# Retention block with FFN on one core: norm outputs split to fp16 in token order and turned by transposing DMAs instead of TensorE

**Trace summary.** How to read it: one execution, slowest core, us unless ns; L and a number is a source line. 1 busy time by engine, 2 the same in 40 slices (tenths; PEclk the granted TensorE clock), 3 DMA queues, 4 the chain that set the end, 5 groups by cost and what they waited for, 6 DMA issues and landing times.

```text
span 239.9 us, 6757 instructions
## 1 busy us (share of the span) xinstructions
PE 197.8 (82%) x2747; PEld 144.2 (60%) x2747; DVE 163.8 (68%) x386; ACT 114.9 (48%) x315; POOL 115.2 (48%) x177
## 2 busy tenths in 40 slices
PE   0389988889989999999999999999995884664440
PEld 0345854665856787778777876877684663443320
DVE  2896683475778588878877876788767697456232
ACT  2358756446176827673675463264435524403300
POOL 0101542027307902991699079626804946915753
PEclk9999999999999999999999999999999998559555
DMA  6980351100200020002500050005003203202022
GB/s 171 362 268 31 98 169 33 59 3 0 90 3 0 4 90 3 0 5 90 157 20 3 3 178 0 3 4 175 3 3 100 78 3 96 81 3 81 7 87 87
DMA packets 15439, 15.90 MB, mean 66 GB/s; under 512 B 688, under 2 KB 14768, under 8 KB 15408
## 3 DMA queue, kind: packets, MB, share of 16 engines
q1 hardware_dynamic: 15408, 15.47, 20.0%
HBM read 11.27 MB, written 4.19 MB: 64 GB/s over the span
## 4 chain that ended last, share of the span: by engine, by line
PE 75%; DVE 12%; issue 3%; ACT 3%; POOL 2%; DMA 2%; POOLq 1%; SPq 0%; DVEq 0%
PE ps L273 19%; PE ps L373 10%; PE ps L294 9%; PE ps L320 8%; PE ps L342 7%; PE ps L399 5%; PE ps L336 5%; PE ps L306 3%; PE ps L385 3%; PE ps L265 2%; DMA wn<-wq 2%; DVE probs L526 2%; PE ps L360 2%; DVE yl L581 2%; DVE f L619 1%
## 5 line engine op out<-in xcount | busy, mean ns | idle before, releaser
L273 PE MATMUL ps<-xh,w16T 128*128 128x512 f16 x128 | 44.2, 389 | 3.0 <-ACT ktok L840 1.4
L526 DVE TENSOR_TENSOR probs<-ps,sq 128x1024 f32<-128x1024 f32 x32 | 39.0, 1218 | 5.6 <-PE ps L320 5.4
L1044 POOL TENSOR_TENSOR res<-f,x 128x512 f32<-128x512 f32 x16 | 20.8, 1298 | 40.8 <-DVE f L626 40.8
L1037 POOL TENSOR_TENSOR f<-f,rows_f 128x512 f32<-128x512 f32 x16 | 20.3, 1270 | 16.7 <-DVE f L619 16.7
L273 PE MATMUL ps<-xl,w16T 128*128 128x512 f16 x64 | 24.8, 387 | 0.0
L320 PE MATMUL ps<-qT,kT 32*128 32x128 f32 x512 | 23.3, 296 | 1.4 <-DVE probs L526 1.3
L373 PE MATMUL ps<-wo,yh 128*128 128x256 f16 x128 | 20.7, 288 | 4.3 <-DVE yl L581 4.3
L273 PEld LDWEIGHTS ps<-xh,w16T 128*128 128x128 f16 x128 | 12.7, 99 | 17.5 <-ACT ktok L840 1.8
L840 ACT COPY ktok<-ps 128x512 f32<-128x512 f32 x16 | 9.3, 587 | 28.9 <-PE ps L306 28.9
L320 PEld LDWEIGHTS ps<-qT,kT 32*128 32x128 f32 x512 | 17.2, 185 | 6.2 <-issue 3.9
L850 ACT COPY y<-ps 128x256 f32<-128x256 f32 x32 | 12.0, 375 | 18.4 <-DVE state L539 6.4
(11 more groups left out here) (113 smaller groups left out, 445.0 us busy)
## 6 DMA issues: line engine op xcount, KB each, us to landing
x<-x SPq DMA_DIRECT2D x8, 512.0 KB, 4.7
res_out<-res SPq DMA_DIRECT2D x8, 512.0 KB, 3.2
xs<-x SPq DMA_DIRECT2D x7, 512.0 KB, 3.5
xs<-x SPq DMA_DIRECT2D x2, 256.0 KB, 2.9
dq<-decay_q SPq DMA_DIRECT2D x1, 512.0 KB, 6.4
dk<-decay_k SPq DMA_DIRECT2D x1, 512.0 KB, 7.3
wn<-wq SPq DMA_DIRECT2D x1, 256.0 KB, 4.9
wn<-wk SPq DMA_DIRECT2D x1, 256.0 KB, 5.2
```

Of the source, the lines that this page charges most:

```text
L273: mm = pe.matmul(ps[:, n, :], w16T[m][:, pw, k, chunk(g)], (xh, xl)[px][b % 2][:, k, :], start=(k == 0 and i == 0), stop=(k == KC - 1 and ...
L526: dve.tensor_tensor(probs[c % 2][:, :, :, :], ps[:, 0:HG, 0:KC * P].rearrange("p h (g t) -> p h g t", g=KC), causal.rearrange("p (a e t) - ...
L1037: pool.tensor_tensor(f[:, two(half), :], f[:, two(half), :], by_tile(1), ALU.add).then_inc(bias_ok, 1)
L1044: pool.tensor_tensor(res[b % 2][:, two(half), :], f[:, two(half), :], x1[b % 3][:, two(half), :], ALU.add).then_inc(res_ok, 1)
```

**Starting point.**

| | before |
|---|---|
| time, median of 2 runs | 242.77 us (240.45 to 245.09) |
| the profiled execution's own time | 241.7 us |
| its span in the trace | 239.9 us |
| TensorE busy | 197.8 us (82%) |
| VectorE busy | 163.8 us (68%) |
| ScalarE busy | 114.9 us (48%) |
| GpSimd busy | 115.2 us (48%) |
| mean granted TensorE clock | 0.936 of full speed |
| share of the chain that ended last | PE 75%, DVE 12% |

**Computes.**

```python
def _layernorm(x, axis=-1, eps=1e-05):
    m = jnp.mean(x, axis=axis, keepdims=True)
    v = jnp.var(x, axis=axis, keepdims=True)
    return (x - m) / jnp.sqrt(v + eps)

# x: (B, L, D) = (8, 512, 256) float32, all weights 256x256 float32
def attn(x, Wq, Wk, Wv, Wo, gn_weight, gn_bias):
    H, dh = 8, 32
    gammas = 1.0 - jnp.exp(jnp.linspace(math.log(1.0 / 32.0), math.log(1.0 / 512.0), H))
    def proj(W):
        return (x @ W.T).reshape(B, L, H, dh).transpose(1, 0, 2, 3)
    qT, kT, vT = (proj(Wq), proj(Wk), proj(Wv))
    def step(S, qkv_t):
        q_t, k_t, v_t = qkv_t
        S = g * S + k_t[..., :, None] * v_t[..., None, :]
        return (S, jnp.einsum('bhde,bhd->bhe', S, q_t))
    _, ys = jax.lax.scan(step, S0, (qT, kT, vT))
    out = ys.transpose(1, 0, 2, 3)
    mean = out.mean(axis=(1, 3), keepdims=True)      # over tokens and head columns
    var = out.var(axis=(1, 3), keepdims=True)
    out = ((out - mean) * jax.lax.rsqrt(var + 1e-5)).reshape(B, L, D) * gn_weight + gn_bias
    return out @ Wo.T

def ffn(x, weights, scale, bias):
    w = (weights >= 0.0) * 2.0 - 1.0
    return jnp.clip(jnp.einsum('bsi,oi->bso', x, w) * scale + bias, -100.0, 100.0)

x = x + attn(_layernorm(x), Wq, Wk, Wv, Wo, gn_weight, gn_bias)
x = x + ffn(_layernorm(x), weights, scale, bias)
```

**Change tried.** Both norms' outputs are split to fp16 in token order: ScalarE copies `xn` to `xt[:, 0]` (and `xn2` to `x2t[:, 0]`) over all 1024 columns at once, VectorE subtracts that copy from the float32 tile, all in SBUF, into `xt[:, 1]` (`x2t[:, 1]`). Each part, 128x1024 fp16, is then turned by one transposing DMA of the SyncE queue into `xT` (`x2T`), from which the matmuls read. TensorE's transposes of both norms are gone for all but batch 0's first norm, and so are two of the eight key transposes of a batch (its last chunk, which no state needs). The program order of VectorE, ScalarE, GpSimd and SyncE is rearranged with it. In the cut parts only names, semaphores and the start's order follow suit.

```diff
@@ -88,11 +88,11 @@
         rs1 = sb("rs1", [P, NT])
         unread1 = sb("unread1", [P, NT, D])
         xn = sb("xn", [P, NT, D])
-        xh = [sb(f"xh{p}", [P, KC, L], F16) for p in range(2)]
-        xl = [sb(f"xl{p}", [P, KC, L], F16) for p in range(2)]
+        xt = sb("xt", [P, 2, NT, D], F16)
+        xT = [sb(f"xT{p}", [P, 2, NT, KC, P], F16) for p in range(2)]
         qT = [sb(f"qT{p}", [P, KC, L]) for p in range(2)]
         kT = [sb(f"kT{p}", [P, KC, L]) for p in range(2)]
-        ktok = [sb(f"ktok{p}", [P, NT, D]) for p in range(2)]
+        ktok = [sb(f"ktok{p}", [P, NT - 1, D]) for p in range(2)]
         v = [sb(f"v{p}", [P, NT, D]) for p in range(2)]
         probs = [sb(f"probs{p}", [P, HG, KC, P]) for p in range(2)]
         state = sb("state", [P, NT - 1, KC, DH])
@@ -123,16 +123,15 @@
         nb2 = sb("nb2", [P, NT])
         unread2 = sb("unread2", [P, NT, D])
         xn2 = sb("xn2", [P, NT, D])
-        hi = sb("hi", [P, KC, L], F16)
-        lo = sb("lo", [P, KC, L], F16)
+        x2t = sb("x2t", [P, 2, NT, D], F16)
+        x2T = sb("x2T", [P, 2, NT, KC, P], F16)
         f = sb("f", [P, NT, D])
         res = [sb(f"res{p}", [P, NT, D]) for p in range(2)]
 
 
 
         ps = ctx.enter_context(nc.psum_tensor("ps", [P, 8, 512], F32))
-        BANK = dict(R1=6, F0=7, K0=6, V0=7, K1=6, gm=7, gv=6, F1=7, Q0=6, X0=7, Q1=6, V1=7, X1=6, W0=7, W1=6, R0=7,
-                    T0=6, T1=7)
+        BANK = dict(R1=6, F0=7, K0=6, V0=7, K1=6, gm=7, gv=6, F1=7, Q0=6, Q1=7, V1=6, W0=7, W1=6, R0=7, T0=6, T1=7)
         FIRST_BANK = dict(Q0=0, Q1=1, K0=2, K1=3, V0=6, V1=7, R0=5, R1=6, T0=6, T1=7)
         DS = slice(KC * P, KC * P + KC * DH)
 
...
@@ -207,6 +210,25 @@
                     return
                 need(sp, res_ok, 2 * (b - 2))
                 sp.dma_start(x1[b % 3][:, :, :], x_v[b]).then_inc(x1_in[b % 3], 16)
+
+            def transpose_x(b):
+                if not live(b, 1):
+                    return
+                if b > 1:
+                    sp.wait_ge(v_ps, 2 * b - 2)
+                for part, done in enumerate((xh_sb, xl_sb)):
+                    sp.wait_ge(done, b)
+                    sp.dma_start_transpose(xT[b % 2][:, part, :, :, :].rearrange("p j k t -> p (j k) t"),
+                                           xt[:, part, :, :].rearrange("p j c -> p (j c)")).then_inc(xT_in[b % 2], 16)
+
+            def transpose_x2(b):
+                if not live(b):
+                    return
+                need(sp, ffn_ps, 2 * b)
+                for part, done in enumerate((hi_sb, lo_sb)):
+                    sp.wait_ge(done, b + 1)
+                    sp.dma_start_transpose(x2T[:, part, :, :, :].rearrange("p j k t -> p (j k) t"),
+                                           x2t[:, part, :, :].rearrange("p j c -> p (j c)")).then_inc(x2T_in, 16)
 
             def store(b):
                 if not live(b):
@@ -231,11 +253,16 @@
             sp.dma_start(wf[:, :, :], halves(ffn_t)).then_inc(w_in, 16)
             sp.dma_start(rows_f[:, :, :], ffn_rows).then_inc(w_in, 16)
             load_x1(0)
-            load_x(3)
             load_x1(1)
             load_x1(2)
-            for r in range(B + 4):
+            transpose_x(1)
+            load_x(3)
+            transpose_x(2)
+            load_x(4)
+            for r in range(1, B + 4):
+                transpose_x(r + 2)
                 load_x(r + 4)
+                transpose_x2(r - 2)
                 store(r - 3)
                 if r > 2:
                     load_x1(r)
@@ -256,21 +283,18 @@
 
             PARTS = ((0, 0), (0, 1), (1, 0))
 
-            def x_transposes(b, k):
-                if not live(b, 1):
-                    return
-                n = bank(f"T{k}", b, xl_sb, 2 * b + k + 1)
-                pe.wait_ge(xn_ok, 2 * b + 2)
-                for j in range(NT):
-                    mm = pe.transpose(ps[:, n, chunk(j)], xn[:, j, chunk(k)], ident)
-                mm.then_inc(xT_ps, 1)
+            def need_xT(b):
+                if b == 0:
+                    pe.wait_ge(first_xl, 2)
+                else:
+                    pe.wait_ge(xT_in[b % 2], 32 * ((b + 1) // 2))
 
             def project(b, m, task, done, read, g):
                 n = bank(task, b, read, 2 * b + g + 1)
-                pe.wait_ge(xl_sb, 2 * b + 2)
+                need_xT(b)
                 for k in range(KC):
                     for i, (pw, px) in enumerate(PARTS):
-                        mm = pe.matmul(ps[:, n, :], w16T[m][:, pw, k, chunk(g)], (xh, xl)[px][b % 2][:, k, :],
+                        mm = pe.matmul(ps[:, n, :], w16T[m][:, pw, k, chunk(g)], xT[b % 2][:, px, :, k, :],
                                        start=(k == 0 and i == 0), stop=(k == KC - 1 and i == len(PARTS) - 1))
                 mm.then_inc(done, 1)
 
@@ -286,12 +310,12 @@
                 if not live(b, first):
                     return
                 n = bank(f"V{half}", b, v_sb, 2 * b + half + 1)
-                pe.wait_ge(xl_sb, 2 * b + 2)
+                need_xT(b)
                 for j in range(2):
                     t, i = 2 * half + j, 0
                     for px, pw in PARTS:
                         for k in range(KC):
-                            mm = pe.matmul(ps[:, n, j * D:(j + 1) * D], (xh, xl)[px][b % 2][:, k, chunk(t)],
+                            mm = pe.matmul(ps[:, n, j * D:(j + 1) * D], xT[b % 2][:, px, t, k, :],
                                            w16T[2][:, pw, k, :], start=(i == 0), stop=(i == 3 * KC - 1))
                             i += 1
                 mm.then_inc(v_ps, 1)
@@ -301,7 +325,8 @@
                     return
                 n = bank(f"R{half}", b, kt_sb, 2 * b + half + 1)
                 pe.wait_ge(k_sb, 2 * b + 2)
-                for j in range(2):
+
+                for j in range(2 - half):
                     for g in range(KC):
                         mm = pe.transpose(ps[:, n, j * D + g * P:j * D + (g + 1) * P],
                                           kT[b % 2][:, g, chunk(2 * half + j)], ident)
@@ -375,34 +400,24 @@
                             i += 1
                 mm.then_inc(wo_ps, 1)
 
-            def x2_transposes(b, k):
-                if not live(b):
-                    return
-                n = bank(f"X{k}", b, lo_sb, 2 * b + k + 1)
-                pe.wait_ge(xn2a_ok, b + 1)
-                pe.wait_ge(xn2b_ok, b + 1)
-                for j in range(NT):
-                    mm = pe.transpose(ps[:, n, chunk(j)], xn2[:, j, chunk(k)], ident)
-                mm.then_inc(x2T_ps, 1)
-
             def ffn(b, half):
                 if not live(b):
                     return
                 n = bank(f"F{half}", b, ffn_sb, 2 * b + half + 1)
-                pe.wait_ge(lo_sb, 2 * b + 2)
+                pe.wait_ge(x2T_in, 32 * (b + 1))
                 if b == 0 and half == 0:
                     pe.wait_ge(wsign_ok, 1)
                 for j in range(2):
                     t, i = 2 * half + j, 0
-                    for part in (hi, lo):
+                    for part in range(2):
                         for k in range(KC):
-                            mm = pe.matmul(ps[:, n, j * D:(j + 1) * D], part[:, k, chunk(t)], wsign[:, k, :],
+                            mm = pe.matmul(ps[:, n, j * D:(j + 1) * D], x2T[:, part, t, k, :], wsign[:, k, :],
                                            start=(i == 0), stop=(i == 2 * KC - 1))
                             i += 1
                 mm.then_inc(ffn_ps, 1)
 
             def first_x_transposes():
-                n = [bank(f"T{k}", 0, xl_sb, k + 1) for k in range(KC)]
+                n = [bank(f"T{k}", 0, first_xl, k + 1) for k in range(KC)]
                 for j in range(NT):
                     pe.wait_ge(first_xn, j + 1)
                     for k in range(KC):
...
@@ -483,29 +494,29 @@
                 head_averages(r - 1, 1)
                 ffn(r - 3, 1)
                 project_q(r + 1, 0)
-                x2_transposes(r - 2, 0)
                 outputs(r, 1)
                 project_q(r + 1, 1)
                 project_v(r + 1, 1)
-                x2_transposes(r - 2, 1)
                 scores(r, 3)
                 outputs(r, 2)
                 out_projection(r - 1, 0)
                 out_projection(r - 1, 1)
                 k_transposes(r + 1, 0)
                 scores(r + 1, 0, 1)
-                x_transposes(r + 2, 0)
-                x_transposes(r + 2, 1)
                 outputs(r, 3)
 
         @block.vector
         def _(dve):
-            def x_low(b, k):
-                if not live(b):
-                    return
-                dve.wait_ge(xh_sb, 2 * b + k + 1)
-                dve.tensor_tensor(xl[b % 2][:, k, :], ps[:, task_bank(f"T{k}", b), :], xh[b % 2][:, k, :],
-                                  ALU.subtract).then_inc(xl_sb, 1)
+            def first_x_low(k):
+                dve.wait_ge(first_xh, k + 1)
```

(143 more changed lines are left out.)

**Effect.** Change in run time: +3.3%.

The changed kernel takes 249.75 us (median of 11 runs, 247.75 to 250.39), the kernel before 243.29 us (median of 10 runs beside it, 240.45 to 245.09). The ratio is 1.0334, 95% interval 1.0289 to 1.0379: the change made the kernel 3.3% slower. The ratio is that of the means over the runs within 1.5% of the fastest of their kernel, which leaves out five of the ten runs of the kernel before (244.15 us and more), so it is not the quotient of the medians. By the ratio the change costs 8.1 us, by the medians 6.5 us. The profiled execution of the changed kernel took 247.19 us, its span is 245.1 us.

The account below looks back on a forecast made before the run. TensorE bounds the steady rounds (busy 22.80 of 22.8 us); once relieved, something else was expected to bind, through VectorE's order and a bank wait. Sum: 242.8 + 7 x 0.6 + 6 + 1 at the start = 254 us, range 235 to 278.

Parts of the forecast that it names:

- the one for the rounds: Steady rounds: each grows by 0.6 us over seven rounds, a round put at 22.5 to 24 us.
- the one for the end: Last 34.9 us, a chain of latencies at clock 0.60: two passes cost 3 us more each, 6 us.
- the one for the start: Start of the kernel: 1 us more, given in the sum without a stated reason.
- TensorE has 2.1 us less work in a round: Steady rounds: removed norm and key transposes save at most 2.6 us, some 2.1 us by spacing; 15 us over seven rounds.
- The key transposes wait for the out projection's bank, 2.5 us a round: Steady rounds: key transposes take over that bank and stand until two residuals are done, about 2.5 us idle.
- the 3.2 us forecast: Steady rounds: state sum to first residual takes some 3.2 us, hardly anything before; wide subtraction about 1.65 us.
- The transposing DMAs cost up to 2 us in a full round: Four 256 KB transposes a round, 3 to 6 us each in one queue; FFN needs second part about 4 us after subtraction.
- The way in which it might have been faster: Bank wait and landings hide in VectorE's 4.7 us slack: 242.8 - 15 + 6 = 234 us; over 2% faster: 0.22.

**Why the prediction was right on the outcome, and where its steps were wrong.**

The forecast was slower, 254 us in a range of 235 to 278, which is 11.2 us above the kernel before. Measured were 249.75 us against 243.29: 6.5 us more by the medians, 8.1 us by the ratio of 1.0334. So the direction held and the size was 3 to 5 us too large. Of the three terms of its sum, the one for the rounds had the wrong sign (+4.2 us, where two traces show -0.8 us over six rounds), the one for the end was close (+6 us, 6.5 us), and the one for the start too small (+1 us, 2.4 us). The outcome did not hang on the wrong one: without it the sum is 249.8 us, still slower.

**The cause of the measured outcome.** The change gave 2.0 us in five rounds and lost 10.5 us in the start and in the draining rounds. Most of that loss is the latency of cast, subtraction and transposing DMA, over which there is no other work to put in those stretches. By the two traces, cut at the same instructions: 2.8 us from the fourth scores to the first group norm, 7.7 us from the sixth group norm (batch 5) to the end, of which 1.2 us go with a wait for a PSUM bank. Three runs show it. With the last rounds in the old order and their second norms on TensorE again, the kernel took 243.04 us, ratio to before 1.0075 (1.0033 to 1.0116) instead of 1.0334. With the old order alone and the DMAs kept it took 246.74 us, 1.0272 (1.0167 to 1.0377). With batch 1's first norm alone on TensorE it took 245.83 us, 1.0230 (1.0083 to 1.0377). The last two intervals reach into the changed kernel's, 1.0289 to 1.0379, so for these the trace decides: the start's stretch fell from 24.2 to 20.7 us, and the last stretch stayed at 40.8 us as long as the DMA was there and was 37.9 us without it.

**TensorE has 2.1 us less work in a round: nearly right, 1.8 us.** Between the same instructions it was busy 22.75 us of a 22.75 us round before and 20.97 us of a 22.47 us round after.

**The key transposes wait for the out projection's bank, 2.5 us a round: right in mechanism, more than twice too large.** The trace has 1.1 us in a full round and 1.8 us in the one behind them. From the state sum to the first residual 2.8 us went by in place of the 3.2 us forecast, since the wide subtraction took 1.27 us and not 1.65; and the out projection, which TensorE ran meanwhile and until 130.7 us in that round, covered more of it than the forecast had allowed. With the subtraction moved behind two residuals the wait was gone and two full rounds took 21.8 us.

**A round grows by 0.6 us: wrong.** A full round shrank by 0.3 us. The sum had put the bank wait above the work saved; with 1.1 us it is below. Of the 1.8 us that TensorE does less in a round, 1.1 us went into the bank wait and 0.4 us into short waits for the mask and the group norm (0.2 us each), and 0.3 us was left. The first two rounds shrank by 0.95 and 0.2 us, so five rounds gave 2.0 us. The sixth, in which the bank wait is 1.8 us, grew by 1.2 us.

**The transposing DMAs cost up to 2 us in a full round: not in the changed kernel.** They were estimated at 3 to 6 us each and landed 3.2 us (second norm) and 3.8 us (first norm) after the issue, medians; the slowest took 5.0 us. In full rounds TensorE did not wait for them. The estimate's danger was real one step away: with the subtraction moved behind two residuals, one DMA took 4.7 us to land, with a load of instructions beginning in the middle of it, and the FFN waited 1.8 us. The Trainium skill, "Advanced Engine Details and Errata", section X-Bar Transpose (TRN2), says that transposing DMAs are as fast as plain ones. This trace roughly agrees for the time to land: 3.1 us for a 256 KB transpose of the second norm in the end, 2.8 us for a plain load of 256 KB.

**The end loses 6 us in two passes: close, 6.5 us, and 1.2 us more in the round ahead of them.** In the last pass, cast 1.05, subtraction 2.33 and DMA 3.1 us make 6.6 us to the first FFN matmul, where transposing on TensorE, also at half clock, needs 3.4 us. The kernel before, from the chain of its end:

```profile
223.61 1.95 PE ps L385 x8
...
225.59 0.59 ACT hi L883
...
226.21 0.70 DVE lo L612
...
227.04 1.88 PE ps L399 x8
```

About 1.1 us of these 3.2 us are not the DMA's: the subtraction met an addition of GpSimd (last section). In the pass before it the size was right and the reason only in part. There TensorE waited 3.6 us for the DMA of batch 5, and the scaling of that FFN stands in front of the group norm's second half on VectorE; with the old order, in which that DMA is issued earlier, this stretch fell from 19.9 to 18.4 us, and with TensorE's transposes besides it was 18.3 us. The other 1.6 us above the 16.7 us of the kernel before no run took back; that stretch ran at a granted clock of 0.81 to 0.91 in these kernels and at 1.00 before. The 1.2 us of the round ahead are the bank wait again: only moving the subtraction took them back (20.75 us, with the changed kernel at 21.8 and the one before at 20.6).

**The start loses 1 us: too small, 2.4 us from the first scores of batch 0 to the first group norm.** Four kernels with the same start lost 1.6 to 1.8 us there. The wait for the first DMA was 2.9 us. In it the granted clock fell from 1.00 to 0.50 (1.2 of 2.4 GHz), after TensorE had been busy for 0.46, 0.62 and 0.10 us of the three microseconds from 27 to 30 us, and it stood there from 30 to 36 us. Six projection matmuls took 2.72 us in it and 1.47 us in the kernel that had no such wait. The forecast gave 1 us for the start without saying of what, and priced neither.

**The way in which it might have been faster.** It was said that the waits could hide in VectorE's slack, with 234 us. Even with the start and the last rounds back on TensorE and the bank wait removed, the kernel took 241.59 us beside 242.81, ratio 0.9991 (0.9922 to 1.0060). Two of its full rounds then lost 1.9 and 1.7 us to the second norm's DMA. An estimate from these rows: without the two waits, and if nothing else came to bind, it would be 3.6 us shorter, some 1.5% under the kernel before. Whether an order exists that keeps both waits away was not tried.

What stays open: the changes of a single stretch carry some tenths of a microsecond of chance, and the start varies. Two kernels that are the same up to the fourth scores came to them at 28.4 and 31.7 us, and the two kernels that turn batch 1's first norm on TensorE took 28.9 and 27.3 us from the first scores to the first group norm. The stretches without the part up to the fourth scores add up to 8.5 us, with the start counted from the first scores to 8.1 us; that the latter meets the ratio's 8.1 us so exactly is in part luck.

**What to carry to other kernels.**

In this kernel, work moved from a full engine to a DMA paid only where other work covered the chain that comes with it, here 1.05 + 1.2 + 3.1 us; in a pipeline's start and end keep the short path, which can be done by batch number in the same program. When a step is made wide (one subtraction of 1024 columns for two of 512), ask what stands behind it in that engine's order: here residuals, a PSUM bank and TensorE. And cut both traces at the same instructions before explaining a total: the full rounds that the change was made for had got faster. A transfer that lands just in time has no reserve: the same DMA that landed in 3.1 us took up to 4.9 us when a load of instructions fell into it.

**What the runs showed of the hardware.**

A subtraction on VectorE with both inputs in SBUF, 128x1024, took 1.23 us alone and 2.32 us when GpSimd began an addition of 1.26 us at the same moment (timeline of the changed kernel's end):

```profile
226.62 1.26 POOL L1049 TENSOR_TENSOR res<-f,x 128x512 f32<-128x512 f32 x1
226.64 2.32 DVE L623 TENSOR_TENSOR x2t<-xn,x2t 128x1024 f16<-128x1024 f32 x1 [2.20 <-ACT x2t L900]
```

The difference, 1.1 us, is nearly the whole addition: they went one after the other, or nearly so. In the kernel with the old order and TensorE's transposes, whose subtractions read PSUM, one ran beside that same addition and took 0.69 us, no longer than the others. So the wide subtractions' mean of 1.60 us hides two cases: five of the eight took 1.23 to 1.27 us, and the three in the draining rounds, each beside an addition of GpSimd, took 1.78, 2.42 and 2.32 us. The Trainium skill, "SBUF — State Buffer", section SBUF: two separate sides, has the rule: a port pair that VectorE with two SBUF inputs and GpSimd hold in turn, each for its whole instruction. The trace agrees, with 2.32 us against 1.23 + 1.26.

A transposing DMA also kept SyncE's queue busy for 1.24 us to issue, where a plain 512 KB store took 0.38 us, and 3.2 us passed from its issue to its landing.

That time is not fixed, and what goes with it is a load of instructions (the page's queue "q8 instruction", 16 KB each, 21 in the changed kernel). In the changed kernel's trace such a load began 0.7 to 3.0 us after the issue of 8 of the 30 transposing DMAs: seven of these landed after 4.0 to 5.0 us, one after 3.3 us. The 22 without one landed after 3.1 to 3.6 us. The two DMAs of batch 1, for which TensorE waited 2.9 us, are of the first kind (5.0 and 4.5 us). In the kernel with the subtraction moved behind two residuals, and in the one with the start and the last rounds on TensorE besides, so are the second-norm DMAs that landed after 3.8 to 4.9 us, five in all. No run moved the loads, so that they are the cause is likely and not shown.
